# Values products of an attention block issued for two key tiles at a time

## The diff under test

The values products of tiles `t - 2` and `t - 1` are issued together at the end of every even tile `t`; odd tiles end without any. `probs` gets four slots, and ScalarE's wait before tile `t` is for the values products of tile `t - 4`.

```diff
-        probs = sb("probs", [P, 2, 4, N])
+        probs = sb("probs", [P, 4, 4, N])
...
-                    last = nc.tensor.matmul(o_ps[32 * i:32 * i + 2 * D, :], v_cols[:, kt, 4 * g + i, :], probs[:, t % 2, i, :],
+                    last = nc.tensor.matmul(o_ps[32 * i:32 * i + 2 * D, :], v_cols[:, kt, 4 * g + i, :], probs[:, t % 4, i, :],
                                             start=(kt == 0), stop=(kt == 3))
...
-                    outputs(b - 1 if t == 0 else b, (t - 1) % QUARTERS)
+                    if t % 2 == 0:
+                        for ahead in (2, 1):
+                            outputs(b - 1 if t == 0 else b, (t - ahead) % QUARTERS)
...
-                                    wait(act, pv_done, 16 * b + t - 1)
+                                    wait(act, pv_done, 16 * b + t - 3)
...
-                                nc.scalar.activation(probs[:, t % 2, i, :], sT_ps[:, sT_bank(u), :], ACT.Exp,
+                                nc.scalar.activation(probs[:, t % 4, i, :], sT_ps[:, sT_bank(u), :], ACT.Exp,
                                                      scale=SCALE).then_inc(exp_done, 1)
```

## What the kernel has to compute

```python
def attn(x, qkv_w, qkv_b, proj_w, proj_b):
    q, k, v = split_heads(x @ qkv_w + qkv_b)            # 16 heads of 8
    a = softmax(einsum('bnhd,bmhd->bhnm', q, k) * 8 ** -0.5)
    return merge(einsum('bhnm,bmhd->bnhd', a, v)) @ proj_w + proj_b

def ffn(x):
    h = silu(tlin(x, w1_w, w1_s)) * tlin(x, w2_w, w2_s)
    h = gelu(tlin(h, h1_w, h1_s))
    h = gelu(tlin(h, h2_w, h2_s))
    return tlin(h, w3_w, w3_s)

x = x + layernorm(attn(layernorm(x)))
x = x + layernorm(ffn(layernorm(x)))
```

## The kernel as it stood

| what | before |
|---|---|
| median of 3 runs | 1549.9 us (1547.19 to 1550.69) |
| the profiled execution's own time | 1548.38 us |
| its span | 1546.6 us |
| granted TensorE clock, mean share | 0.939 |
| TensorE matmul busy | 1399.4 us (90%) |
| VectorE busy | 1137.0 us (74%) |
| ScalarE busy | 984.3 us (64%) |
| GpSimd busy | 489.0 us (32%) |

### Profiler output for the unedited kernel

How to read it: one execution, slowest core, us unless ns; L and a number is a source line. 1 busy time by engine, 2 the same in 40 slices (tenths; PEclk the granted TensorE clock), 3 DMA queues, 4 the chain that set the end, 5 groups by cost and what they waited for, 6 DMA issues and landing times. The chain is left out here.

```text
span 1546.6 us, 25110 instructions
## 1 busy us (share of the span) xinstructions
PE 1399.4 (90%) x7292; PEld 696.2 (45%) x7292; DVE 1137.0 (74%) x1967; ACT 984.3 (64%) x1654; POOL 489.0 (32%) x617
## 2 busy tenths in 40 slices
PE   6998999999999999999999999999989999998774
PEld 3443444444444444444444444444444444443443
DVE  3565878787887878787887878797887878685432
ACT  0353566767676775767676776777676776766332
POOL 2100223334233333334233333334332333222223
PEclk8698999999999998999999999999999999998978
DMA  5012120203121121203121121203121121200000
GB/s 129 12 37 33 30 39 23 38 15 60 19 50 28 38 35 28 38 14 59 18 48 28 37 36 29 37 14 59 18 52 24 38 35 31 34 21 15 12 0 14
DMA packets 54324, 51.15 MB, mean 33 GB/s; under 512 B 10232, under 2 KB 36216, under 8 KB 54264
## 3 DMA queue, kind: packets, MB, share of 16 engines
q1 hardware_dynamic: 54272, 50.50, 17.2%
HBM read 11.61 MB, written 4.19 MB: 10 GB/s over the span
## 5 line engine op out<-in xcount | busy, mean ns | idle before, releaser
L818 DVE TENSOR_REDUCE maxes<-s_ps 128x2 f32<-128x1024 f32 x506 | 615.3, 1216 | 262.0 <-PE s_ps L527 261.8
L657 ACT ACTIVATE probs<-sT_ps 128x512 f32<-128x512 f32 x1024 | 555.4, 597 | 345.7 <-PE sT_ps L508 343.7
L508 PE MATMUL sT_ps<-q_rows,k_rows 26*128 26x512 f32 x1024 | 280.1, 511 | 25.3 <-ACT probs L657 25.2
L540 PE MATMUL o_ps<-probs,v_cols 128*16 128x512 f32 x2048 | 287.3, 635 | 3.9 <-DVE o_group L696 3.7
L527 PE MATMUL s_ps<-k_rows,q_rows 24*128 24x512 f32 x1012 | 262.6, 515 | 18.3 <-DVE maxes L818 10.0
L508 PEld LDWEIGHTS sT_ps<-q_rows,k_rows 26*128 26x128 f32 x1024 | 105.0, 187 | 357.8 <-issue 215.0
L412 PE MATMUL fill_ps<-hid_a,h1T 128*128 128x512 f32 x768 | 227.9, 424 | 22.7 <-DVE hid_a L702 14.2
L412 PE MATMUL fill_ps<-hid_a,h2T 128*128 128x512 f32 x768 | 236.2, 426 | 6.2 <-ACT pre L567 4.7
L412 PEld LDWEIGHTS fill_ps<-hid_a,h1T 128*128 128x128 f32 x768 | 133.9, 192 | 86.4 <-issue 32.9
L412 PEld LDWEIGHTS fill_ps<-hid_a,h2T 128*128 128x128 f32 x768 | 135.3, 194 | 54.9 <-issue 22.5
L567 ACT ACTIVATE pre<-fill_ps,sh 128x512 f32<-128x512 f32 x128 | 88.0, 688 | 98.4 <-PE fill_ps L412 97.0
(11 more groups left out here) (100 smaller groups left out, 1588.3 us busy)
## 6 DMA issues: line engine op xcount, KB each, us to landing
q_rows<-q_split SPq DMA_DIRECT2D x256, 48.0 KB
k_rows<-k_split SPq DMA_DIRECT2D x256, 48.0 KB
o_chan<-o_group SPq DMA_DIRECT2D x256, 32.0 KB
x_in<-in_L_attn_x SPq DMA_DIRECT2D x16, 256.0 KB, 2.9
x_res<-in_L_attn_x SPq DMA_DIRECT2D x16, 256.0 KB, 3.3
out_x<-y_out SPq DMA_DIRECT2D x16, 256.0 KB, 3.3
q_rows<-max_rows SPq DMA_DIRECT2D x128, 8.0 KB
gated<-in_L_ffn_h_w SPq DMA_DIRECT2D x1, 1024.0 KB, 8.4
```

What stands on the lines that cost most here:

```text
L508: nc.tensor.matmul(sT_ps[:, sT_bank(u), :], k_rows[strip, g, P * kt:P * kt + P], q_rows[strip, g, :], start=True, stop=True).then_inc(sT_d ...
L540: last = nc.tensor.matmul(o_ps[32 * i:32 * i + 2 * D, :], v_cols[:, kt, 4 * g + i, :], probs[:, t % 2, i, :], start=(kt == 0), stop=(kt == 3))
L657: nc.scalar.activation(probs[:, t % 2, i, :], sT_ps[:, sT_bank(u), :], ACT.Exp, scale=SCALE).then_inc(exp_done, 1)
L818: nc.vector.reduce_max(maxes[:, g % 2, qt, i:i + 2], banks, AX.X).then_inc(max_done, 1)
```

## Expected

TensorE was taken to pace the kernel on average, standing still where VectorE's row maxima come late. Losses less savings gave +1.0 us an iteration, +14 us over 14, less some weight for the clock case: 1561 us, range 1531 to 1582.

## On the chip

Run time went up by 2.5%.

| what | before | after |
|---|---|---|
| median | 1548.6 us (1542.6 to 1550.7, 4 runs) | 1585.4 us (1579.2 to 1596.0, 4 runs) |
| ratio | | 1.0251, 95% interval 1.0188 to 1.0314 |
| span of the profiled execution | 1546.6 us | 1577.4 us |
| mean granted TensorE clock, profiled execution | 0.939 | 0.931 |
| the other three executions after | | 0.918, 0.926, 0.924 |

What follows compares the result with a forecast made beforehand.

Steps and rivals of the forecast that it cites:

- the sum: Per iteration: 2.0 us lost at tiles 4 to 8, about 0.7 us returned at tile 1, 0.2 to 0.3 us saved by joins; balance +1.0 us.
- that cover is lost, and where first: Start of tile 4: without the values group TensorE waits for VectorE's maximum and pays the group afterwards, about 0.9 us.
- the small terms: Two savings: 0.10 us for each joined pair of values groups, and about 0.7 us at tile 1's wait for exponentials.
- A join: End of even tiles: two values groups issued together save 0.10 us, at most 13 us in all, where TensorE does not wait.
- The wait for exponentials at tile 1: Tile 1: a second group covers the 1.38 us wait, but tile 0 starts earlier, so about 0.7 us is given back.
- the wait of tile 8: End of tile 8: coming earlier only lengthens the 1.56 us wait for the v bank; its group is paid behind it, about 0.9 us.
- the term for tiles 4 to 8: Groups paid after the waits at tiles 4 and 8, about 0.9 us each, some returned in tile 5; put at 2.0 us an iteration.
- the clock was counted on one side only: Tile 1: with the wait shortened, TensorE's clock no longer falls behind it, returning near 2 us an iteration; time about 1535 us.
- the likeliest case of the prediction: Whole kernel slower, chance 0.57: balance +1.0 us an iteration, +14 us over 14 full iterations, before weight for the clock case.

## Afterwards

### Why the prediction got the direction right and the size wrong

The forecast was a slowdown of 11 us, to 1561 us with a range up to 1582 us; the kernel took 1585.4 us against 1548.6 us, 37 us or 2.5% more, outside the range. The forecast was a sum of terms that came to about +1.0 us in each of 14 iterations. The step that failed is the clock: the sum had no term for TensorE falling to half clock in tiles 6 to 8, where most of the loss arose.

**The main cause.** Before the change every odd tile ended with a group of values products (0.98 us), and VectorE used that time to finish the row maxima that the next scores wait for. The change takes this cover away, so that TensorE stands still at the start of tiles 4, 6 and 8, and puts two groups (a pair) behind the next tile; at the end of tile 8 VectorE then stood idle for 5.72 us. TensorE's waits for maxima rose from 10.0 to 35.6 us. But by the trace most of the cost does not appear as a wait. It is a slower clock: over ten whole iterations, which took 33.9 us more, TensorE was idle for 12.1 us more and busy for 21.8 us more with the same products, and the granted clock fell from 0.96 to 0.93. TensorE fell to half clock sooner, and ran the joined pair of tile 8 in 3.48 us instead of 1.84 us. As an estimate, these clocks mean about 7 us at half clock in each iteration before and 13 us after, and the 6 us more are worth at most 3 us of the 3.4 us that an iteration lost.

Two runs bear this out. With pairs at tiles 2 and 8 alone the kernel was 2.7% slower than before; in ten iterations TensorE was idle for only 4.2 us more, but busy for 29.9 us more, at a clock of 0.92. With all pairs, and useless products in the gaps of tiles 7 and 8, the clock stayed up (0.952) and the kernel was 1.1% slower than before (0.4 to 1.9%) instead of 2.5% (1.9 to 3.1%).

**Right: that cover is lost, and where first.** The prediction named the scores at the start of tile 4, and there a wait of 0.56 us appeared where there had been none. The place of a pair decides, and neither the join nor the four slots: keeping pairs at tiles 2 and 8 alone gave the loss by itself (2.7%), and keeping them at tiles 14 and 0 alone made the kernel 1.5% faster. With maxima over half the keys, so that VectorE is ahead, tiles 2 and 3 lost nothing; but tiles 6 to 9 still lost 2.5 us an iteration, so late maxima are not the condition of the loss there.

**Right: the small terms.** A join was put at 0.10 us; it saved 0.12 us (1.84 us for a pair, 1.96 us for two groups). The wait for exponentials at tile 1 was to shrink by 0.7 us; in the iteration shown it fell from 1.38 to 0.68 us.

**Wrong: the wait of tile 8.** The prediction had TensorE come earlier to a wait in tile 8, for the bank of PSUM that VectorE empties of `v` (the v bank), wait longer there, and pay the group behind it, about 0.9 us. The wait became shorter: 17.1 us in 14 waits instead of 22.2 us. That tiles 8 and 9 took 1.29 us more, near the predicted term, is luck; what cost the time there was the pair at half clock.

**Wrong: the term for tiles 4 to 8 was too small.** It was put at 2.0 us an iteration, with some of the wait of tile 4 coming back in tile 5. By the timelines the tiles 2 to 9, from the scores of tile 2 to those of tile 10, take 4.4 us more (1.30 - 0.03 + 1.85 + 1.29). The 1.30 us include a wait of 0.5 us for `y_out` in tile 2 that the sum did not have. What came back in tile 5 was lost again at tile 6, whose first scores wait 1.0 us for maxima. Of the 1.85 us of tiles 6 and 7 more than half is the clock: the four iterations without a fall there take 9.56 us, the mean is 10.72 us, and before the change it was 8.87 us. Tiles 12 and 13, not in the sum, lose another 0.5 us.

**Wrong: the clock was counted on one side only.** The prediction let the clock help, through the shorter wait at tile 1. It did: tiles 0 and 1 take 11.61 us instead of 13.05 us, twice the 0.7 us of the sum, since before the change four of the ten iterations ran at half clock behind that wait (13.9 us for these tiles, 12.45 us in the others). But behind the wait for the v bank, which was counted as a wait alone, TensorE already ran at half clock before the change (granted clock 0.86 over 12 us), and the change moved 1 us of work into that stretch and thinned out what came ahead of it: the first scores of tile 8 now wait 0.42 us. The clock fell before the wait for the v bank instead of after it, the granted clock over the 12 us fell to 0.72, and in six of ten iterations instead of three it also fell around tile 6, near a wait of 1.01 us. The mean clock went down, from 0.939 to between 0.918 and 0.931, where the likeliest case of the prediction had it unchanged.

That the clock falls beside short stops fits what the Trainium skill, "TensorE: Matmul & The Clock Gate", section "A second HAM failure mode: psum-queue depth-cycling", tells of another kernel, where brief idle times between groups of matmuls sent the clock up and down. This case's trace agrees in part: a stop of 1.01 us at the start of tile 6 stands ahead of products that take 1.65 us instead of 0.97 us, but in other iterations a stop of 1.02 us at the same place stands ahead of products that take 0.97 us.

**Open.** What decides in which iterations the clock falls around tile 6 was not found. How the 1.1% that remains with the clock up divides among tiles was not tried by a run of its own; the timelines put it at tiles 2 and 3 (+1.3 us an iteration), 6 and 7 (+2.0 us, with a clock fall in some iterations) and 12 and 13 (+0.5 us), against gains at tiles 8, 9, 0 and 1. With the pair of tile 8 alone undone the kernel was 1.6% slower than before, at a clock of 0.930; that run does not say how much of tile 8's share is waiting and how much is clock. How the whole loss divides between waiting and clock is known only by the estimate above.

### What to carry to other kernels

A block of work that sits between a producer and a consumer on another engine is cover for that engine's latency, even when the trace shows no wait there; before batching such blocks, look how late the other engine's result already comes at the place that will lose its block (here 0.05 us before the scores that needed it). Batch only where the other engine's result does not come late: the same join gave 1.5% at two places, where the waits for maxima stayed at 11.2 us, and cost 2.7% at two others. Price moved work at the clock of the stretch that it moves into, and add to a new stop of TensorE what the clock may lose behind it.

### What the runs showed of the hardware

Ten useless products of 512 columns in each iteration, put into gaps of TensorE, made the changed kernel faster: its ratio to the kernel before fell from 1.0251 to 1.0112, because the granted clock over the 12 us around tile 8 was 1.00 instead of 0.72. The length of a single stop does not tell whether the clock falls: a stop of 1.0 us at the start of tile 6 stood beside a fall to half clock in six of ten iterations and left the clock full in four. Half clock lasted into the next full group of work: in the kernel with pairs at tiles 2 and 8 alone it made up 10.4 us of a 20 us stretch.
